# Graph attention kernel: the linear stage split into a pass for the left products and a pass for the right products

**Profile.** How to read it: one execution, slowest core, us unless ns; L and a number is a source line. 1 busy time by engine, 2 the same in 40 slices (tenths; PEclk the granted TensorE clock), 3 DMA queues, 4 the chain that set the end, 5 groups by cost and what they waited for, 6 DMA issues and landing times.

```text
span 3908.7 us, 96982 instructions
## 1 busy us (share of the span) xinstructions
PE 3428.4 (88%) x18582; PEld 2724.0 (70%) x18583; DVE 2963.4 (76%) x9953; ACT 2630.5 (67%) x9033; POOL 1918.1 (49%) x1958
## 2 busy tenths in 40 slices
PE   3899999999999999786999999999999734499994
PEld 3688888888888888475777777777777424366662
DVE  4488888888888888875999999999999878221112
ACT  1388888888888888524888888888888523111210
POOL 1166666666666664024777677776777023311110
PEclk9999999999999999898999999999999965699997
DMA  5255555555555554005555555555655091321215
GB/s 135 73 132 128 128 128 127 127 127 128 127 127 128 127 127 106 11 1 137 146 143 143 142 143 143 142 144 142 143 144 142 12 207 44 90 75 61 81 54 142
DMA packets 306982, 449.91 MB, mean 115 GB/s; under 512 B 53204, under 2 KB 244869, under 8 KB 306922
## 3 DMA queue, kind: packets, MB, share of 16 engines
q0 software_dynamic: 94336, 246.64, 25.9%
q1 hardware_dynamic: 212586, 202.64, 21.4%
HBM read 399.01 MB, written 49.76 MB: 115 GB/s over the span
## 4 chain that ended last, share of the span: by engine, by line
PE 19%; ACT 13%; issue 9%; DVE 6%; ACTq 2%; DVEq 1%; SPq 1%; DMA 1%; POOL 1%; POOLq 0%
PE ps L1009 6%; PE ps L999 5%; ACT ETs L722 4%; PE ps L879 3%; ACT Es L710 3%; ACT zs L704 2%; PE ps L913 2%; PE ps L889 2%; ACT resc L724 1%; ACT old_min L735 1%; ACT mpos L746 1%; ACTq L698 1%; DVE zs L1280 1%; POOL tok_buf L644 1%; DVE H L1464 1%
## 5 line engine op out<-in xcount | busy, mean ns | idle before, releaser
L630 POOL DMA_INDIRECT xj<-xl_table,src_step x1760 | 1697.2, 964 | 919.5 <-PE ps L879 557.0
L879 PE MATMUL ps<-xj,Es 128*125 128x256 f32 x3520 | 936.9, 388 | 62.7 <-ACT Es L710 61.0
L913 PE MATMUL ps<-XR,ST 128*128 x3520 | 926.5, 386 | 52.0 <-DVE ST L1293 33.2
L1280 DVE CUSTOM_DVE_ANT_0 zs<-zs,att_relu 128x256 f32<-128x256 f32 x1760 | 844.9, 480 | 11.5 <-ACT zs L704 9.6
L879 PEld LDWEIGHTS ps<-xj,Es 128*125 128x125 f32 x3520 | 599.2, 187 | 213.2 <-DVE H L1255 64.9
L913 PEld LDWEIGHTS ps<-XR,ST 128*128 128x128 f32 x3520 | 602.5, 191 | 121.8 <-issue 71.1
L1303 DVE TENSOR_TENSOR zs<-xj,ps 128x514 f32<-128x514 f32 x880 | 602.9, 685 | 11.4 <-PE ps L913 4.1
L704 ACT ACTIVATE zs<-zs 128x512 f32<-128x512 f32 x880 | 545.5, 620 | 88.7 <-issue 80.2
L889 PEld LDWEIGHTS ps<-ident,nlog 128*125 128x125 f32 x3520 | 457.5, 186 | 194.5 <-DVE nlog L1280 146.9
L889 PE MATMUL ps<-ident,nlog 128*125 128x128 f32 x3520 | 575.6, 286 | 6.8 <-DVE nlog L1280 6.1
L1271 DVE CUSTOM_DVE_ANT_0 mk<-mpos,ps,old_min 125x256 f32<-125x256 f32 x880 | 422.9, 481 | 148.9 <-PE ps L893 124.6
(11 more groups left out here) (241 smaller groups left out, 4347.2 us busy)
## 6 DMA issues: line engine op xcount, KB each, us to landing
dst_b<-dst_rows SPq DMA_DIRECT2D x880, 128.0 KB
xj<-xl_table,src_step POOLq DMA_INDIRECT x1760
XR<-in_L_ffn_w SPq DMA_DIRECT2D x16, 1024.0 KB, 7.7
ST<-ea_rows SPq DMA_DIRECT2D x880, 2.0 KB
xl_table<-XL SPq DMA_DIRECT2D x10, 1124.4 KB
tok_buf<-mpos SPq DMA_DIRECT2D x1, 7838.5 KB
XR<-tok_buf SPq DMA_DIRECT2D x8, 899.5 KB
y_tok<-mpos SPq DMA_DIRECT2D x1, 6144.0 KB
```

The lines of the kernel that those rows point to most:

```text
L630: g.indirect_dma_start(xj[:, s, u, :], None, xl_table[l], bass.IndirectOffsetOnAxis(src_step[:, u, k:k + 1], 0)).then_inc(s_xj[s], 16)
L879: mm = t.matmul(ps[0:PB, 6, 0:D], Es[:, s, u, :], xj[:, r, u, 0:D], start=u == 0, stop=u == G - 1)
L913: mm = t.matmul(ps[:, 2 * s + u, 0:W], ST[:, r, u * P:(u + 1) * P], XR[:, bass.ds(blocks[j], 1), :].rearrange("p o w -> p (o w)"), start=T ...
L1280: return v.tensor_tensor_reduce(zs[:, s, u, 0:D], zs[:, s, u, 0:D], att_relu[:, :], 1.0, zs[:, s, u, D:W], ALU.mult, ALU.add, nlog[:, r, u ...
```

**Starting point.**

| | before |
|---|---|
| median of three executions | 3907.43 us (3906.66 to 3908.99) |
| profiled execution, its own time | 3910.88 us |
| its span | 3908.7 us |
| mean granted TensorE clock | 0.95 |
| PE busy | 3428.4 us (88%) |
| PE weight load busy (beside PE) | 2724.0 us (70%) |
| DVE busy | 2963.4 us (76%) |
| ACT busy | 2630.5 us (67%) |
| POOL busy | 1918.1 us (49%) |
| busy PE / DVE, 100 to 180 us (layer 0, linear stage) | 69.90 / 40.51 of 80 us |
| busy PE / DVE, 1720 to 1800 us (layer 1, linear stage) | 66.53 / 53.66 of 80 us |

**Reference program.**

```python
def _gatv2(x, src, dst, eattr, Wl, Wr, We, att, b, n):
    xl = x @ Wl                      # (6250, 256) @ (256, 256)
    xr = x @ Wr
    ee = eattr @ We
    xj = xl[src]
    h = jax.nn.leaky_relu(xj + xr[dst] + ee, SLOPE)
    logits = h @ att
    ...
    out = jax.ops.segment_sum(xj * alpha[:, None], dst, n)
    return out + b

h = _gatv2(x, src, dst, eattr, Wl1, Wr1, We1, att1, b1, n)
h = _prelu(_bn_train(h, g1, beta1), a1)
h = _gatv2(h, src, dst, eattr, Wl2, Wr2, We2, att2, b2, n)
...
x = x + _L0_gnn_ref(_layernorm(x, axis=-1), edge_index, edge_attr_2, ...)
```

**Patch.** The linear stage of each layer now runs in two passes. In the first, TensorE transposes every block and forms only the left product; ScalarE copies the transposes into `H` itself (the block's own place, which has been read by then), where they are kept, and the left product to `XL`, and the table is written chunk by chunk. In the second pass TensorE forms the right products of all 50 blocks from the kept transposes, and VectorE copies them to `XR` and clears each chunk of `H` once its ten blocks are done; GpSimd no longer clears. TensorE's loop over the blocks and VectorE's copies to `XR` are unrolled. On SyncE the table writes of a layer (and in layer 0 the writes of the source indices) now stand ahead of the loads of `rows` and `slope`, and so ahead of the wait for all inputs of layer 1.

```diff
--- before.py
+++ after.py
@@ -15,7 +15,6 @@
 
 
 from contextlib import ExitStack
-from itertools import chain
 
 import concourse.bass as bass
@@ -161,7 +160,7 @@
         Es = sb("Es", [P, 2, G, PB])
         staged = mk
-        hT = Es
+        hT = H[:, :, 0:2 * PB]
         Srow = sb("Srow", [P, 2, G, P])
         nlog = sb("nlog", [P, 4, G])
@@ -321,6 +320,7 @@
 
         s_staged = sem("s_staged")
+        s_lin_r = sem("s_lin_r")
         s_tp, s_hT, s_lin, s_xr, s_xl = (sem(n) for n in ("s_tp", "s_hT", "s_lin", "s_xr", "s_xl"))
         s_table = sem("s_table")
@@ -458,20 +458,21 @@
                 for j in range(2):
                     sp.dma_start(XR[PB + j:PB + j + 1, :, :], WeB[0:1, j:j + 1, :].to_broadcast([1, NB, W])).then_inc(s_we, 16)
+                if l == 0:
+                    sp.dma_start(src_rows[0:KF * P, :].rearrange("(k q) e -> q k e", q=P), src_f[:, 0:KF, :]).then_inc(s_src_out, 16)
+                    sp.dma_start(src_rows[KF * P:, :], src_f[0:LASTK, KF, :]).then_inc(s_src_out, 16)
+
+                xl_v = xl_table[l].rearrange("(b p) w -> p b w", p=PB)
+                for c in range(CH):
+                    sp.wait_ge(s_xl, NB * l + CB * (c + 1))
+                    for a, b_ in PARTS:
+                        sp.dma_start(xl_v[a:b_, c * CB:(c + 1) * CB], XL[a:b_, c * CB:(c + 1) * CB]).then_inc(s_table, 16)
+
                 if l:
                     sp.wait_ge(s_feat, NB // 2)
...
                     sp.dma_start(rows[:, i, :], v.partition_broadcast(P)).then_inc(s_rows, 16)
                 sp.dma_start(slope[:, :], a_d.partition_broadcast(P)).then_inc(s_rows, 16)
-                if l == 0:
-                    sp.dma_start(src_rows[0:KF * P, :].rearrange("(k q) e -> q k e", q=P), src_f[:, 0:KF, :]).then_inc(s_src_out, 16)
-                    sp.dma_start(src_rows[KF * P:, :], src_f[0:LASTK, KF, :]).then_inc(s_src_out, 16)
-
-                xl_v = xl_table[l].rearrange("(b p) w -> p b w", p=PB)
-                for c in range(CH):
-                    sp.wait_ge(s_xl, NB * l + CB * (c + 1))
-                    for a, b_ in PARTS:
-                        sp.dma_start(xl_v[a:b_, c * CB:(c + 1) * CB], XL[a:b_, c * CB:(c + 1) * CB]).then_inc(s_table, 16)
 
                 sp.wait_ge(s_edges_out, 16 * 6)
@@ -610,16 +611,12 @@
             for l in range(2):
                 base = l * STEPS
-                for c in range(CH):
-                    if l:
-                        with pool.Fori(0, CB // 2) as turn:
-                            pool.wait_ge(s_feat, turn + (c * (CB // 2) + 1))
-                            for j in range(2):
-                                slot_free(turn * 2 + (c * CB + j), s_tp, NB)
-                                staged_copy(H, turn * 2 + (c * CB + j), j)
-                    pool.wait_ge(s_staged, l * NB + (c + 1) * CB)
-
-                    g.memset(chunk(Hn, c), 0.0).then_inc(s_cleared, 1)
+                if l:
+                    with pool.Fori(0, NB // 2) as turn:
+                        pool.wait_ge(s_feat, turn + 1)
+                        for j in range(2):
+                            slot_free(turn * 2 + j, s_tp, NB)
+                            staged_copy(H, turn * 2 + j, j)
                 pool.wait_ge(s_step_idx, 1)
                 pool.wait_ge(s_table, 32 * CH * (l + 1))
@@ -678,14 +675,13 @@
                         s = j % 2
                         act.wait_ge(s_tp, l * NB + k + 1)
-                        if reused(k, 0, 2) or l:
-                            act.wait_ge(s_lin, l * NB + k - 1)
-                        a.activation(hT[:, s, :, :], ps[:, 4 + s, 0:2 * PB].rearrange("p (c n) -> p c n", c=2), ACT.Copy).then_inc(s_hT, 1)
+                        act.sem_inc(s_tick)
+                        a.activation(hT[:, bass.ds(k, 1), :], ps[:, 4 + s:5 + s, 0:2 * PB], ACT.Copy).then_inc(s_hT, 1)
                     if live(k, 1, NB):
                         s = (j - 1) % 2
                         act.wait_ge(s_lin, l * NB + k)
                         act.sem_inc(s_tick)
-                        a.activation(XL[0:PB, bass.ds(k - 1, 1), :], ps[0:PB, 2 * s:2 * s + 1, 0:W], ACT.Copy).then_inc(s_xl, 1)
+                        a.activation(XL[0:PB, bass.ds(k - 1, 1), :], ps[0:PB, s:s + 1, 0:W], ACT.Copy).then_inc(s_xl, 1)
 
                 act.wait_ge(s_stairs, 1)
@@ -841,22 +837,27 @@
                 base = l * STEPS
                 pe.wait_ge(s_wext, l + 1)
-                for k, j in periods(pe, NB, 2, 1):
+                for k in range(NB + 1):
                     if live(k, 0, NB):
                         if reused(k, 0, 2) or l:
                             pe.wait_ge(s_hT, l * NB + k - 1)
                         pe.wait_ge(s_staged, l * NB + k + 1)
-                        transposed(j, s_tp)
+                        transposed(k % 2, s_tp)
                     if live(k, 1, NB):
-                        s = (j - 1) % 2
+                        s = (k - 1) % 2
                         pe.wait_ge(s_hT, l * NB + k)
                         if reused(k, 1, 2) or l:
                             pe.wait_ge(s_xl, l * NB + k - 2)
-                            pe.wait_ge(s_xr, l * NB + k - 2)
-                        for h in range(2):
-                            for c in range(2):
-                                mm = t.matmul(ps[0:PB, 2 * s + h, 0:W], hT[:, s, c, :], Wlr[:, c, h * W:(h + 1) * W], start=c == 0, stop=c == 1)
+                        for c in range(2):
+                            mm = t.matmul(ps[0:PB, s, 0:W], hT[:, k - 1, c * PB:(c + 1) * PB], Wlr[:, c, 0:W], start=c == 0, stop=c == 1)
                         mm.then_inc(s_lin, 1)
+                for k in range(NB):
+                    s = k % 2
+                    if k >= 2:
+                        pe.wait_ge(s_xr, l * NB + k - 1)
+                    for c in range(2):
+                        mm = t.matmul(ps[0:PB, 2 + s, 0:W], hT[:, k, c * PB:(c + 1) * PB], Wlr[:, c, W:2 * W], start=c == 0, stop=c == 1)
+                    mm.then_inc(s_lin_r, 1)
 
                 if l == 0:
@@ -1179,16 +1180,16 @@
                     op().then_inc(s_feat if i == 3 else s_in_link, 1)
 
-            def xr_out(l, k, j):
-                dve.wait_ge(s_lin, l * NB + k + 1)
-                v.tensor_copy(XR[0:PB, bass.ds(k, 1), :], ps[0:PB, 2 * (j % 2) + 1:2 * (j % 2) + 2, 0:W]).then_inc(s_xr, 1)
+            def xr_out(l, k):
+                dve.wait_ge(s_lin_r, l * NB + k + 1)
+                v.tensor_copy(XR[0:PB, k, :], ps[0:PB, 2 + k % 2, 0:W]).then_inc(s_xr, 1)
 
             for l in range(2):
...
                 if l == 0:
                     weight_products(0)
-                    for k, j in chain(blocks_by_chunk(dve, 0), [(NB + 1, 1)]):
+                    for k, j in blocks_by_chunk(dve, 0):
                         if j == 0 and isinstance(k, int) and k < NB:
                             c = k // CB
@@ -1206,15 +1207,14 @@
                             if c + 1 < CH:
                                 block_stats(Hn, k + CB)
-                        if live(k, 2, NB):
-                            xr_out(l, k - 2, j)
                 else:
-                    for t, j in periods(dve, NB // 2, 5, 2):
-                        if live(t, 0, NB // 2):
-                            next_input(t)
-                        if live(t, 2, NB // 2):
-                            for u in range(2):
-                                xr_out(l, t * 2 - 4 + u, u)
+                    for t, j in periods(dve, NB // 2, 5, 0):
+                        next_input(t)
+
+                for k in range(NB):
+                    xr_out(l, k)
+                    if k % CB == CB - 1:
+                        v.memset(chunk(Hn, k // CB), 0.0).then_inc(s_cleared, 1)
 
                 if l == 0:
                     dve.wait_ge(s_step_T, 1)
```

More of the change, by code:

```diff
@@ L474, in _ @@
                         sp.dma_start(xl_v[a:b_, c * CB:(c + 1) * CB], XL[a:b_, c * CB:(c + 1) * CB]).then_inc(s_table, 16)
+                if l:
+                    sp.wait_ge(s_feat, NB // 2)
+                for i, v in enumerate((b_d, g_d, beta_d)):
+                    sp.dma_start(rows[:, i, :], v.partition_broadcast(P)).then_inc(s_rows, 16)
+                sp.dma_start(slope[:, :], a_d.partition_broadcast(P)).then_inc(s_rows, 16)
                 sp.wait_ge(s_edges_out, 16 * 6)
```

**Effect.** The kernel needs nearly the same time, 0.26% more.

| | before | after |
|---|---|---|
| median of eight executions | 3907.87 us (3905.14 to 3910.12) | 3918.72 us (3916.31 to 3921.32) |
| ratio after / before, 95% interval | | 1.0026 [1.0016, 1.0036] |
| span of the profiled execution | 3908.7 us | 3914.4 us |

A forecast was written before the change was run, and what follows sets the result against it. TensorE was taken to bound layer 0 where the change acts. Layer 0 losing 4.5 us and layer 1 gaining 6 and about 2 us summed to -3.5 us: 3903.5 us predicted, between 3890 and 3916.

The forecast's parts named there:

- nothing in the edge loops changes: Edge loops of both layers: claimed unchanged by the reordering, so they add nothing to the forecast sum.
- The strongest way to be slower: Both layers: VectorE's breaks and clears stop TensorE more, right products end some 10 us later each; 3919 us; slower, chance 0.15.
- Layer 0's linear stage: Layer 0 before its edge loop: first gather moves from 183.06 to about 187.5, 4.5 us lost.
- The earlier start: Layer 0: copies of the transposes, released by the index writes, begin about 3 us earlier.
- The first pass: Layer 0, transposes and left products: 1.12 us a block plus start and breaks, ending near 133.
- the four breaks: Layer 0, first pass: VectorE closing a chunk's statistics, less well hidden, costs 12 us over four times.
- The second pass with its clears: Layer 0, right products: 50 x 0.87 = 43.5 us, plus clears stopping TensorE 1.6 us four times and the last whole.
- Layer 1's linear stage: Layer 1 before its edge loop: 6 us gained at the start, about 2 more for rows already there.
- The mechanism: Layer 1: table written alongside the inputs instead of after them, first gathers landed when the edge loop can begin.
- the first right product: Layer 1: first pass ends near 1755, from 2.95 us a pair of input operations; put at 76.7 us.
- pass and clears: Layer 1: second pass with its clears adds 53 us, so the edge loop can begin near 1808.
- The sum of what was weighed: Whole kernel: layer 0's loss and layer 1's gain together give -3.5 us, a small difference of two larger terms.

**Why the prediction was wrong.**

**The main cause: the place of the loop in VectorE's instruction stream.** The kernel became slower (3918.72 for 3907.87 us, ratio 1.0026 [1.0016, 1.0036]) because layer 0's edge loop took 1380.2 us instead of 1367.9, though its code is the same. In each turn of eight steps VectorE pauses for 0.11 us at a fixed place of its stream. In the kernel before that place lies behind the minimum over the tile, where nothing waits for it; the change made the stream ahead of the loop 25 instructions longer, by writing out one by one the 50 copies to `XR` and the clears, and the place fell on the minimum, which is on the loop's critical path. The 0.11 us also pushed a comparison into the part of GpSimd's gather in which it takes 0.53 instead of 0.35 us (seen in the traces, not tested by itself). The mean turn grew from 24.95 to 25.17 us, which over 54 turns is the 12.2 us. With three empty VectorE instructions ahead of the loop the changed kernel took 3903.11 us, with a ratio to before of 0.9994 [0.9985, 1.0004]; with four in the kernel before, and nothing else changed, that took 3919.03 us (3905.35 without), and with eight 3904.55. With the changed kernel's loop entered 5.1 us later, by a wider clear ahead of it and with every instruction at its place, a turn still took 25.17 us.

**The step that failed** is the sentence "nothing in the edge loops changes", by which layer 0's loop stood at nothing in the sum. It is true of the work and false of the time: the loop measured +12.2 us. A diff that lengthens or shortens one engine's stream ahead of a hot loop moves all of that loop; here this was worth more than everything that was weighed.

**The strongest way to be slower** was named wrongly too. It was to be VectorE's breaks between chunks of ten blocks and its clears, stopping TensorE more than allowed (a first pass of 1.3 us a block, 3 us per clear), and right products that end 10 us later in each layer, at 3919 us. The time was nearly that, but the blocks between the breaks of the first pass followed each other every 1.11 us, a clear stopped TensorE for 1.74 us, in layer 0 the last copy to `XR` starts 6.1 us later than before (180.04 for 173.94 us) and only 1.8 us of that are left at the first addition, and layer 1's stage got shorter. The number was met by another mechanism and does not confirm this one.

**Layer 0's linear stage, forecast 4.5 us slower:** in this pair of traces 1.3 us at the first gather (184.40 for 183.06) and 1.8 at the first addition. The pair understates it: the kernel before began its additions at 188.1, and at 188.0 and 186.4 us with four and eight empty instructions, the changed one at 189.9, and at 191.4 with three, which is 3.2 us later on average. The earlier start, forecast at 3 us, was right (3.0 us). The first pass ended at 128.2 us, not 133: the four breaks in which VectorE closes the statistics of a chunk of ten blocks cost 7.8 us together and not the 12 put down. The second pass with its clears took 54.9 us for the 52 to 53 in the sum.

**Layer 1's linear stage, forecast 8 us faster:** from its first input operation to the first addition 137.4 us for 140.3, so 2.9 faster (2.1 against the mean of the kernel before without, with four and with eight empty instructions: 140.3, 139.4 and 138.8). The mechanism was right: the table was finished early and the first additions found their rows. The sizes were off in three small terms that add to 5: the first right product came after 78.8 us (forecast 76.7), pass and clears took 54.9 (forecast 53), and the loop's first VectorE instruction came 1.0 us after the last clear, which was left out.

**The sum of what was weighed, -3.5 us,** is not confirmed. (From 3907.43 us for the kernel before it gives 3903.9 us and not the 3903.5 predicted, which changes nothing.) Once the place is neutral the change is worth -2.2 us (3903.11 against 3905.35), with an interval that holds both -3.5 and 0. But the two linear stages, which are what was weighed, come to about +1 us by the traces (+3.2 and -2.1); what brings the total near -3.5 lies in the edge loops, which were put at nothing (layer 1's took 1216.3 us in the changed kernel with three empty instructions, and 1217.8 to 1221.0 in the kernel before with or without empty instructions). That is luck. The range was too narrow because it held only errors of the terms named.

**Layer 1's edge loop** came 4.9 us faster, which was not forecast either. With four or eight empty instructions in the kernel before it took 1217.8 and 1218.0 us for 1221.0, so about 3 us of it come with the place alone; the rest was not isolated. A candidate that the traces show: the loop of layer 1 holds two places with such a pause in the kernel before and one in the changed kernel.

**What to carry to other kernels.**

When a change moves a tight loop of one engine within its instruction stream, compare the time of a turn of that loop before and after, even where its code is untouched; a step of the turn that is slower by the same amount each time is the sign. Before a small loss or gain (here 0.3%) is put down to the idea of a change, time the kernel with a few empty instructions ahead of the loop, in a spot where the engine waits anyway. Place pauses where the engine waits, and keep what other engines wait for away from them.

**What the runs showed of the hardware.**

- VectorE paused for about 0.11 us ahead of one place of its stream in each turn of a loop of 188 instructions, at instruction 586 or 587 (counted from 0) in all six programs, wherever the loop began (434, 438, 442, 459, 462). A second such pause stands 128 instructions ahead of it where the loop reaches back that far: in the kernel before, ahead of 458, two neighbouring instructions of the sequencer lie 0.19 us apart instead of 0.07, and with eight empty instructions the gap there is 0.38 us instead of 0.27. In layer 1's loop the kernel before shows two pauses of 0.12 us, again about 128 instructions apart (the gap ahead of 1105 is 0.37 us instead of 0.25, that ahead of 1231 0.26 instead of 0.14). That the pause is an instruction fetch is argued, not shown. The Trainium skill ("Runtime: NRT & Kernel Launch", "Instruction fetch mechanics") says that an engine's instructions come in blocks of 256 and that crossing a block's border is mostly hidden. The traces agree on fixed places that are often hidden, and show 0.11 us where one is not; the places they show are 128 instructions apart and not 256.
- In layer 0's edge loop the comparison of 125x256 fp32 values took 0.35 us when it began up to 0.46 us or from 0.71 us after the start of a gather's issue on GpSimd. When it began in between (0.53 to 0.70 us), it ended 1.06 to 1.07 us after that start, whenever it had begun: 55 times before and 128 times after, so it took 0.53 us at the most and 0.35 at the least. It is a coincidence in time, not taken apart by a run. The Trainium skill ("SBUF — State Buffer", "SBUF: two separate sides") describes a pair of ports that VectorE, in some of its operations, and GpSimd lock against each other for a whole instruction; the traces would fit such a lock only if it were held in a late part of the 0.95 us that the gather's issue takes, to about 0.71 us, and not for the whole of it.
- Clearing 125x2560 fp32 values took VectorE 2.19 us, as long as GpSimd needs (2.23), and stopped TensorE's products behind two PSUM banks for 1.74 us in each of the eight clears that had products behind them.
